# A fused two-block decoder: expert routing from the raw residual, and the last attention sums issued before the last attention values

## The diff under test

1. The router's logits are computed from the transposed residual sum before its normalising (`Y` through `XNT`), with router weights from which their mean over the 128 features has been taken (`RCENT`, whose column sums are made earlier by a matmul with ones, and kept by ScalarE). The largest logit of a token is the same one, as the normalising subtracts the mean and multiplies by a positive number.
2. The shared expert's matmuls move behind the masks: three of four ahead of the experts' matmuls, the last one among them. The one-hot is written in bf16 by the compare itself.
3. For the last pair of heads, the sums go into another bank and are issued ahead of the values; VectorE takes the reciprocal when the sums are there, and then waits for the values. The last feed-forward piece goes behind the last projection, and two of VectorE's feed-forward pieces trade places with the divisions.
4. The 34 unread matmuls ahead of the transposes become 8, 8 and 16 in three places.

```diff
     return t == 0 or i % 2 == 1
 
 
-SINGLE_PS = {name: n + 1 for n, name in enumerate(("kc", "rmsT", "v1", "wsum", "cnT", "xk", "xv", "g", "rt", "us"))}
+SINGLE_PS = {name: n + 1 for n, name in enumerate(("kc", "rmsT", "v1", "wsum", "cnT", "xk", "rc", "xv", "g", "rt", "us"))}
 
 
 CAUSAL_COUNT, causal_made = {}, [0, 0]
...
 FILL = {
     'start': 10, ('qkv', 1): 1, ('stacks', 0): 28, ('stacks', 1): 1, (0, 0, 0): 49, (0, 0, 1): 8, (0, 0, 5): 8,
     ('ffn', 1): 18, ('ffn', 2): 24, ('window', 0): 8, ('to_wide', 0): 8, ('to_wide', 1): 4, ('to_wide', 2): 34,
-    'norm': 34,
+    'sum5': 8, 'logits': 8, 'norm': 16,
 }
 AT_00 = (0, 2, 3, 4)
 AT_01 = (2, 2, 5, 5, 6, 6, 7, 1, 1, 2, 3, 4, 8, 8, 10)
...
         LMAX, LREC = 232, 248
         XREC, LOGMAX, ONEHOT, FIRST = 336, 344, 352, 368
         PAD = 400
+        RSUM, RCENT = 200, 208
         CTX_BLOCK = NT
         FIRST_MAXIMA = (0, 2, 1, 3)
         FIRST_Q_BANK = (0, 7)
...
         def value_bank(c):
 
             return 1 if c == NP - 1 else 5
+
+        def sum_bank(c):
+
+            return 3 if c == NP - 1 else value_bank(c)
 
         def halves(a, part):
 
...
                 for c in range(FFC):
                     ins = mm(bank(t, 0, P), HT[:, t, c * P:c * P + P], W2Q[:, c, :], start=c == 0, stop=c == FFC - 1)
                 ins.then_inc(sig["f_ps"], 1)
+            pe.wait_ge(sig["w_in4"], 16)
+            mm(bank(6, NK * XD, NE), ones[:], weight("router"), start=True, stop=True).then_inc(*single("rc"))
             for k in range(NK):
                 ins = mm(bank(6, k * XD, XD), CNT[:, k * P:k * P + P], weight("xv"), start=True, stop=True)
             ins.then_inc(*single("xv"))
...
                 pe.wait_ge(sig["xsum"], c + 1)
                 for part, one in enumerate((ONE16[:, 0].bitcast(BF16), ONE16[:, 1])):
                     for h in range(2):
-                        ins = mm(PS[h * XD:(h + 1) * XD, value_bank(c), S:2 * S], one, halves(XS[:, c % 2], part)[:, h * S:h * S + S],
+                        ins = mm(PS[h * XD:(h + 1) * XD, sum_bank(c), S:2 * S], one, halves(XS[:, c % 2], part)[:, h * S:h * S + S],
                                  start=part == 0, stop=part == 1, skip_group_check=True)
                 ins.then_inc(sig["den_ps"], 1)
 
             def wide_out(c):
                 pe.wait_ge(sig["oT"], c + 1)
                 for t in range(NT):
-                    ins = mm(bank(7, t * P, P), OT[:, c, t * P:t * P + P], weight("xo")[:, c * P:c * P + P],
-                             start=c == 0 and t == 0, stop=c == NP - 1 and t == NT - 1, skip_group_check=True)
-                if c == NP - 1:
-                    ins.then_inc(sig["y_ps"], 1)
+                    mm(bank(7, t * P, P), OT[:, c, t * P:t * P + P], weight("xo")[:, c * P:c * P + P],
+                       start=c == 0 and t == 0, stop=False, skip_group_check=True)
 
             def wide_ff(i):
 
...
             def wide_ff_out(i):
                 pe.wait_ge(sig["ff"], i + 1)
                 for t in range(NT):
-                    mm(bank(7, t * P, P), FF[:, i, t * P:t * P + P], weight("ff2")[:, i * P:i * P + P],
-                       start=False, stop=False, skip_group_check=True)
+                    ins = mm(bank(7, t * P, P), FF[:, i, t * P:t * P + P], weight("ff2")[:, i * P:i * P + P],
+                             start=False, stop=i == FFC - 1, skip_group_check=True)
+                if i == FFC - 1:
+                    ins.then_inc(sig["y_ps"], 1)
 
             first_wide_q(0)
             for n, step in enumerate(to_wide(1)):
...
                     wide_row(c + 1)
                 if c >= 2:
                     wide_out(c - 2)
-            wide_weigh(NP - 1)
             wide_ff(3)
             wide_sums(NP - 1)
+            wide_weigh(NP - 1)
             wide_ff_out(0)
             wide_ff_out(1)
             wide_out(NP - 2)
             wide_ff_out(2)
+            wide_out(NP - 1)
             wide_ff_out(3)
-            wide_out(NP - 1)
 
 
             pe.wait_ge(sig["px"], NP * NK)
+            keep_warm("sum5", 4)
+            transpose_tiles(Y, 5, "yT_ps", "y5", (1, 1))
+            keep_warm("logits", 4)
+            pe.wait_ge(sig["yT"], 1)
+            pe.wait_ge(sig["rcent"], 1)
+            for t in range(NT):
+                ins = mm(bank(1, t * NE, NE), XNT[:, t * P:t * P + P], sm(RCENT, NE), start=True, stop=True)
+            ins.then_inc(*single("rt"))
             keep_warm("norm", 4)
             transpose_tiles(X, 0, "xT_ps", "x5", (1, 2))
-            pe.wait_ge(sig["xT"], 7)
-            pe.wait_ge(sig["w_in4"], 16)
-            for t in range(NT):
-                ins = mm(bank(1, t * NE, NE), XT[:, t * P:t * P + P], weight("router"), start=True, stop=True)
-            ins.then_inc(*single("rt"))
-            for c in range(4):
-                ins = mm(bank(2 + c // 2, (c % 2) * S, S), weight("ugs")[:, c * P:c * P + P], XT[:], start=True, stop=True)
-            ins.then_inc(*single("us"))
-            keep_warm("chosen", 4)
+            def shared_up(c):
+
+                return mm(bank(2 + c // 2, (c % 2) * S, S), weight("ugs")[:, c * P:c * P + P], XT[:], start=True, stop=True)
+
             pe.wait_ge(sig["oh"], 1)
             for e in range(NE):
                 for t in range(NT):
                     ins = mm(bank(4 + e // 2, (e % 2) * S + t * P, P), OHB[:, t, e:e + 1].to_broadcast([P, P]), identb[:], start=True, stop=True)
                 if e % 2:
                     ins.then_inc(sig["mb_ps"], 1)
+            pe.wait_ge(sig["xT"], 7)
+            for c in range(3):
+                shared_up(c)
             for i in range(2):
                 for part, c in enumerate((i, 2 + i)):
                     for e in range(NE):
...
                             pe.wait_ge(sig["xm"], e // 2 + 1)
                         ins = mm(bank(i, part * S, S), weight("ug")[:, e * 512 + c * P:e * 512 + c * P + P], XM[:, e, :],
                                  start=e == 0, stop=e == NE - 1)
+                    if i == 0 and part == 0:
+                        shared_up(3).then_inc(*single("us"))
                 ins.then_inc(sig["ug_ps"], 1)
                 if i == 0:
                     pe.wait_ge(sig["hs"], 1)
...
             f(KHL[0:64, :], PS[0:64, 7, :], ACT.Copy).then_inc(*did())
             f(KHX[64:128, :], PS[64:128, 7, :], ACT.Copy).then_inc(*did("khi"))
             act.wait_ge(sig["single_ps"], SINGLE_PS["xv"])
-            f(VX[:], bank(6, 0, NK * XD).rearrange("p (k d) -> p k d", k=NK), ACT.Copy).then_inc(*did("xkv"))
+            f(VX[:], bank(6, 0, NK * XD).rearrange("p (k d) -> p k d", k=NK), ACT.Copy).then_inc(*did())
+            act.wait_ge(sig["single_ps"], SINGLE_PS["rc"])
+            f(sm(RSUM, NE), bank(6, NK * XD, NE), ACT.Copy).then_inc(*did("xkv"))
 
 
             def high_parts2(t):
...
             wide_tanh(3)
 
 
+            act.wait_ge(sig["yT_ps"], 1)
+            f(XNT[:], bank(5, 0, S), ACT.Copy).then_inc(*did("yT"))
             copy_xT(7)
             act.wait_ge(sig["single_ps"], SINGLE_PS["us"])
             f(THS[:].rearrange("p c n -> p (c n)"), bank(3), ACT.Tanh, scale=0.5).then_inc(*did("ths"))
...
                 dve.wait_ge(sig["xmx_ps"], n + 1)
                 v.tensor_reduce(NMW[:, c, m:m + 1], bank(1 + n % 2 if n else 3), AX.X, ALU.max, negate=True).then_inc(*did("xmax"))
 
+            def centred_router():
+
+                dve.wait_ge(sig["xkv"], 1)
+                v.scalar_tensor_tensor(out=sm(RCENT, NE), in0=sm(RSUM, NE), scalar=-1.0 / D, in1=weight("router"), op0=ALU.mult,
+                                       op1=ALU.add).then_inc(*did("rcent"))
+
             def wide_norm(c):
 
+                dve.wait_ge(sig["den_ps"], c + 1)
+                if c == NP - 1:
+                    settle()
+                v.reciprocal(XR, bank(sum_bank(c), S, S)).then_inc(*did())
+                settle()
                 dve.wait_ge(sig["pvx_ps"], c + 1)
-                dve.wait_ge(sig["den_ps"], c + 1)
-                v.reciprocal(XR, bank(value_bank(c), S, S)).then_inc(*did())
-                settle()
                 v.tensor_tensor(OT[:, c, :], bank(value_bank(c), 0, S), XR, ALU.mult).then_inc(*did("oT"))
 
             def wide_ff(i):
...
                     wide_low(c + 2)
                 else:
                     wide_ff(c + 2 - NP)
+                if c == NP - 1:
+                    centred_router()
                 if c == 0:
                     for t in range(NT):
                         norm_apply(X, Y, (t,), norms[2, t], "x4")
+            wide_ff(2)
             wide_norm(NP - 2)
-            wide_ff(2)
+            wide_norm(NP - 1)
             wide_ff(3)
-            wide_norm(NP - 1)
             dve.wait_ge(sig["y_ps"], 1)
-            v.tensor_tensor(Y[:], bank(7, 0, S).rearrange("p (t n) -> p t n", t=NT), X[:], ALU.add).then_inc(*did())
```

(11 more changed lines are left out.)

## What the kernel has to compute

```python
def xattn(x, context):                        # 16 heads of 64, context of 512 rows, one key/value head
    xn, cn = layer_norm(x, g, b), layer_norm(context, cg, cb)
    sim = q_heads(xn @ Wq) @ (cn @ Wk).T * 64 ** -0.5
    out = merge(softmax(sim) @ (cn @ Wv)) @ Wo
    h, gate = split(xn @ Wff1)
    return out + silu(gate) * h @ Wff2

def ffn(x):                                   # 8 experts of hidden width 256, and a shared one
    onehot = one_hot(argmax(x @ router.T))
    y = sum_e onehot[:, e] * ((silu(x @ gate_e.T) * (x @ up_e.T)) @ down_e.T)
    return y + silu(x @ w_gate_s.T) * (x @ w_up_s.T) @ w_down_s.T

x = layernorm(x + xattn(x, ctx))              # layernorm: no gain, no bias
x = layernorm(x + ffn(x))
```

## Baseline

| | before |
|---|---|
| median of 3 runs | 212.22 us (211.62 to 213.18) |
| profiled execution, its own time | 212.0 us |
| its span on the slowest core (core 1) | 210.3 us |
| spans of the other cores | 205.6 to 208.2 us |
| mean granted TensorE clock, core 1 | 0.968 |
| the same, the other cores | 0.975 to 0.992 |
| TensorE busy | 180.1 us (86%) |
| VectorE busy | 145.2 us (69%) |

### Its profile

How to read it: one execution, slowest core, us unless ns; L and a number is a source line. 1 busy time by engine, 2 the same in 40 slices (tenths; PEclk the granted TensorE clock), 3 DMA queues, 4 the chain that set the end, 5 groups by cost and what they waited for, 6 DMA issues and landing times.

```text
span 210.3 us, 4369 instructions; the slowest of 8 cores (205.6 to 210.3 us)
## 1 busy us (share of the span) xinstructions
PE 180.1 (86%) x1715; PEld 121.2 (58%) x1715; DVE 145.2 (69%) x362; ACT 87.0 (41%) x175; POOL 84.2 (40%) x110
## 2 busy tenths in 40 slices
PE   4776887877999879999984968999999996999992
PEld 3375565453765557568761324444465675788991
DVE  7589726739868877885677488888898385355163
ACT  3034575152521645836315566877664500100000
POOL 8975423699611020000210277677879711000002
PEclk9999699999999999999999589999999999699999
DMA  5999993000000000000000000000000000000000
GB/s 108 187 293 312 351 344 119 0 3 0 5 3 0 0 2 3 0 3 0 6 0 0 0 0 3 0 0 2 5 0 3 0 0 0 3 0 0 0 3 25
DMA packets 2036, 9.37 MB, mean 45 GB/s; under 512 B 224, under 2 KB 864, under 8 KB 1760
## 3 DMA queue, kind: packets, MB, share of 16 engines
q1 hardware_dynamic: 2016, 9.09, 15.0%
HBM read 8.96 MB, written 0.13 MB: 43 GB/s over the span
## 4 chain that ended last, share of the span: by engine, by line
PE 62%; DVE 23%; ACT 4%; issue 4%; DMA 3%; POOL 1%; SPq 1%; POOLq 0%; DVEq 0%; ACTq 0%
PE PS L970 7%; PE PS L858 6%; PE PS L482 4%; PE PS L848 4%; DMA R<-in_rows 3%; PE PS L849 3%; DVE NMW L1896 3%; PE PS L569 3%; PE PS L985 3%; PE PS L456 2%; DVE NMP L1491 2%; PE PS L874 2%; PE PS L830 2%; PE PS L486 2%; DVE X L1438 2%
## 5 line engine op out<-in xcount | busy, mean ns | idle before, releaser
L1276 POOL TENSOR_TENSOR SM<-SM,powm 128x1 f32<-128x1 f32 (+2 forms) x12 | 7.3, 609 | 57.4 <-DVE SM L1432 57.4
L1896 DVE TENSOR_REDUCE NMW<-PS 128x1 f16<-128x512 f32 x32 | 20.7, 686 | 7.9 <-PE PS L830 7.4
L1217 ACT ACTIVATE AREA<-PS,LN_LIFT 128x512 f32<-128x512 f32 x32 | 20.4, 685 | 7.6 <-PE PS L849 4.6
L1399 POOL TENSOR_TENSOR VP<-VP,AREA 128x512 f32<-128x512 f32 x16 | 20.3, 1272 | 7.4 <-ACT AREA L1217 6.6
L1013 ACT ACTIVATE AREA<-PS,LN_LIFT 128x512 f32<-128x512 f32 (+1 forms) x24 | 14.6, 632 | 20.1 <-PE PS L460 12.9
L412 PE MATMUL PS<-identb 128*128 128x128 bf16 x235 | 17.8, 237 | 2.7 <-POOL identb L1261 2.1
L412 PEld LDWEIGHTS PS<-identb 128*128 128x128 bf16 x235 | 16.4, 108 | 4.2 <-POOL identb L1261 2.1
L1491 DVE TENSOR_REDUCE NMP<-PS 128x4 f16<-128x512 f32 (+2 forms) x24 | 14.3, 625 | 4.4 <-PE PS L429 4.2
L1902 DVE RECIPROCAL V<-PS 128x256 f32<-128x256 f32 x8 | 14.1, 1757 | 2.9 <-PE PS L867 2.6
L858 PE MATMUL PS<-AREA,VX 128*64 128x256 f32 x128 | 15.6, 385 | 0.0
L1395 POOL TENSOR_TENSOR VP<-AREA 128x512 f32<-128x512 f32 x8 | 10.3, 1288 | 11.3 <-ACT AREA L1217 11.3
(11 more groups left out here) (308 smaller groups left out, 413.5 us busy)
## 6 DMA issues: line engine op xcount, KB each, us to landing
W<-in_w SPq DMA_DIRECT2D x1, 3460.0 KB, 27.0
W<-in_w SPq DMA_DIRECT2D x1, 1888.0 KB, 17.7
AREA<-in_convrows SPq DMA_DIRECT2D x1, 768.0 KB, 13.0
AREA<-in_w SPq DMA_DIRECT2D x1, 512.0 KB, 9.6
R<-in_rows SPq DMA_DIRECT2D x1, 512.0 KB, 10.4
W<-in_w SPq DMA_DIRECT2D x1, 416.0 KB, 13.4
W<-in_w SPq DMA_DIRECT2D x1, 259.0 KB, 8.9
W<-in_w SPq DMA_DIRECT2D x1, 256.0 KB, 3.6
```

What stands on the lines that cost most here:

```text
L1217: f(PX[:, c % 2, kt, :], bank(3 + (NK * c + kt) % 2), ACT.Exp, scale=float(XD) ** -0.5, bias=LN_LIFT[:]).then_inc(*did("px"))
L1399: g_.tensor_tensor(XS[:, c % 2], XS[:, c % 2], PX[:, c % 2, kt], ALU.add).then_inc(*did("xadd" if kt == NK - 1 else None))
L1896: v.tensor_reduce(NMW[:, c, m:m + 1], bank(1 + n % 2 if n else 3), AX.X, ALU.max, negate=True).then_inc(*did("xmax"))
```

## Expected

The prediction took the chain from wide attention's last values to the experts as the bound, the slowest core setting the time. Gains of 0.9, 0.35 and just under half of 1.5, less 0.1, made 1.8 us: 210.4 us, range 209.1 to 212.0.

## Timing with the edit

Run time went down by 1.3%.

| | before | after |
|---|---|---|
| median | 212.70 us (211.62 to 213.73, 4 runs) | 209.42 us (208.53 to 210.93, 4 runs) |
| ratio, 95% interval | | 0.9865 (0.9817 to 0.9912) |
| span of the slowest core | 210.3 us (core 1) | 206.8 us (core 7) |
| spans of the other cores | 205.6 to 208.2 us | 203.9 to 205.8 us |
| span, mean over all cores and runs on record | 208.4 us (17 runs, standard error 0.15) | 205.8 us (4 runs, standard error 0.23) |

Executions in which the cores of one die ran longer at a lower clock (three of the kernel before, one of the last experiment) are left out of all comparisons.

A forecast was written before the change was run, and what follows sets the result against it.

The forecast's parts named there:

- Two terms of the sum: Gains at full clock: 0.9 us from last values to residual add, 0.35 us from add to first expert matmul.
- the third, a chance: Behind the add, core 1's 1.5 us lost to the lower clock may vanish; weighed at a little under half.
- The reciprocal runs under the values, TensorE's queue then sets the add; gain 0.9 us.: End of wide attention: reciprocal (1.75 us) runs under 1.95 us of values; TensorE's queue ends near 174.4; gain 0.9 us.
- Choice ready some 4.0 us after the add, masks 1.1, shared work 1.3, last quarter 0.4: 6.8 us against 7.17, gain 0.35 us.: Add to first expert matmul: early logits bring the choice sooner, 6.8 us against core 0's 7.17; gain 0.35 us.
- The shared work stays on TensorE's path; most of the saved wait is only filled by it.: Between add and experts: shared expert's matmuls still occupy TensorE, filling most of the saved wait; gain there 0.35 us.
- Core 1 lost another 1.5 us to the lower clock; this may vanish; a little under half.: Shared work behind the add: core 1's 1.5 us clock loss may vanish as TensorE idles less; weight just under half.
- 0.1 us for the column sums.: Charge of 0.1 us against the gain for the column sums of the router, made earlier.
- The strongest way to the other side: the filler leaves gaps in which the clock falls.: Masks, shared work and first expert matmuls run at half speed on one core, costing over 3 us; time 214.5 us.

The follow-up runs named there:

- the last experiment: The changed kernel without the 8, 8 and 16 unread matmuls around the routing; 212.52 us against 212.06 us before (ratio 0.9989).
- attention part alone: The kernel before with point 3 of the change only; 210.82 us against 213.16 us (ratio 0.9899).
- router part alone: The changed kernel with point 3 undone, so points 1, 2 and 4 only; 210.38 us against 213.16 us (ratio 0.9876).

## Afterwards

### Why the prediction was right, and which terms of its sum were too small

The forecast was 210.4 us (209.1 to 212.0), a gain of 1.8 us; the kernel took 209.42 us against 212.70, a gain of 3.3 us (ratio 0.9865, 0.9817 to 0.9912, so 1.9 to 3.9 us). The forecast counted from 212.22 us, the median known then. The direction and the two shortened waits were right, and the time lies in the range, near its lower end; the gain was 1.5 us larger than forecast, and more weight had been put on a change within 1% (0.50) than on the one over 1% that came (0.42). Two terms of the sum were measured too small, and the third, a chance, came out in full.

**The main cause.** Two waits were shortened, on every core: the last reciprocal (1.76 us), which had stood behind the last values and behind VectorE's last feed-forward piece, now runs beside those values, and the choice of expert is complete 3.56 us after the residual add, not 5.66 us, so that the masks no longer stand behind the shared expert's work, and a quarter of that work goes among the experts. From the last cast of the sums to the add: 7.44 to 6.15 us. From the add to the shared expert's down projection: 14.18 to 13.21 us. Together 2.26 us at full clock. With the attention part alone the first stretch was 6.15 us and the second unchanged; with the router part alone it was the other way round (7.42 to 7.45 us, then 13.21 us). In the two profiled executions the rest of the slowest core's gain is TensorE's lower clock: it took 1.49 us of that core's span before, and no core of the changed kernel had it there.

**"The reciprocal runs under the values, TensorE's queue then sets the add; gain 0.9 us."** The outcome was right: the changed kernel's chain of waits goes through TensorE alone there, without a reciprocal. The size was 1.29 us. The values ended about 0.2 us sooner than reckoned (3.24 us after the start of the last cast, where the sum needs about 3.5), and the six pieces behind them took 2.9 us (1.09 + 4 x 0.45) where 0.5 us each had been charged: the rows of four matmuls have a duration of 0.61 us but start 0.45 us apart. Starts, not durations, price a full queue. The account of the old wait was incomplete: before the change the last sums were done at 171.44 us, and the reciprocal started at 172.34 us, behind the last feed-forward piece in VectorE's own queue. The forecast named the order of sums and values as the lever; the order in VectorE's queue was changed with it, and what each is worth alone was not measured.

**"Choice ready some 4.0 us after the add, masks 1.1, shared work 1.3, last quarter 0.4: 6.8 us against 7.17, gain 0.35 us."** This is the term that was mis-sized most: 3.62 us to the masks' start, then 0.90, 1.35 and 0.33, 6.20 us in all, and the gain 0.97 us. The choice came 0.4 us sooner than reckoned, and the masks held the queue for 0.90 us, not for the 1.07 us of their row.

**"The shared work stays on TensorE's path; most of the saved wait is only filled by it."** Right, though "most" is just over half. The choice came 2.1 us sooner and the down projection only 0.97 us sooner. With the shared work put back ahead of the masks, 0.38 us was left of that; with the logits taken late and the shared work behind the masks, the down projection came 0.92 us later than before. Only both together pay.

**"Core 1 lost another 1.5 us to the lower clock; this may vanish; a little under half."** The lower clock behind the add vanished in the profiled run; one outcome does not say whether the weight was too low. Over the profiles, the old routing (logits from the normalised input, shared work ahead of the masks) had the lower clock behind the add on 1 of 8 cores (kernel before) and on 2 of 8 (attention part alone); the new one on 0 of 24 (the whole change, the router part alone, and the shared work ahead of the masks). With the logits taken late and the shared work behind the masks it was 2 of 8 again, although 20 unread matmuls stood in that wait. That is too few cores to call a rate, but the other end is clear: with the unread matmuls taken out, 8 of 8 cores had it. The Trainium skill ("TensorE: Matmul & The Clock Gate", Part 1) gives TensorE two states, 1.2 GHz when idle and 2.4 GHz when busy. The trace agrees, with six passes of the same work in 2.86 us at a granted clock of 0.50 and in 1.51 us at 1.00.

**"0.1 us for the column sums."** Their matmul costs nothing. From a matmul of the normalised context, 2.4 us ahead of it, to a residual add on VectorE at about 107 us took 35.33 to 35.36 us on all sixteen cores of the two profiles, with the column sums and without.

**"The strongest way to the other side: the filler leaves gaps in which the clock falls."** That gaps bring the clock down is borne out, but with the change's split of 8, 8 and 16 it did not show on any of the eight profiled cores. Without those matmuls the kernel took 212.52 us against 212.06 before (0.9952 to 1.0026): no gain on the slowest core that can be told from none, with the 5.87 us from the add to the first expert matmul grown to 7.25 to 8.02 us. It cost 1.7 to 2.7 us on each core up to the down projection, not over 3. Over all cores and runs the mean span was 207.8 us, 2.0 us over the changed kernel's.

What stays open is part of the 1.0 us between the 2.26 us of the stretches and the 3.3 us of the medians. Averaged over all cores and runs the span fell from 208.4 to 205.8 us, by 2.6 us with a standard error of 0.3. That is 0.3 us more than the stretches give, the size to expect if a few cores in each run lose 1.5 us to the lower clock, but not clear of the noise. The rest is what the slowest core of an execution gained over the mean core. It is not explained: only one execution of each kernel has a trace, and the cores come to the last cast up to 3.2 us apart before the change is ever reached.

### What to carry to other kernels

Where several cores must all be ready, compare stretches between two events on every core: here they repeat to 0.03 us, while medians of four runs left a per cent open. When a chain on a second engine is cut short, what the first engine has queued in front of the result decides how much is kept: moving the choice forward (0.38 us) and getting the shared work out of its way (a loss of 0.92 us by itself) were worth 0.97 us only together. A shorter chain has its own small gaps, and the unread matmuls have to be dealt out again to cover each of them; here that was worth 1.8 of the 2.3 us on the profiled cores.

### What the runs showed of the hardware

- Short gaps were enough for the lower clock here: none was over 0.73 us on core 0 of the kernel without unread matmuls between the transposes and the masks, yet with TensorE busy for 1.20 of 2.50 us the granted clock was 0.58 over the next 4 us. All eight cores had the lower clock there.
- The same program on eight cores meets the lower clock at different places: on the changed kernel, core 7 had 0.67 from 110 to 120 us and 0.82 from 120 to 130 us, core 1 had 0.83 and 1.00, and core 7 reached the last cast 2.9 us later (168.18 against 165.24 us). Windows of core 7, then of core 1:

```profile
110.00:120.00 10.00, 7.06 (x25) 2.77 (x23) 6.09 (x14) 5.31 (x13) 1.65 (x2) 0.67 0.00 0
120.00:130.00 10.00, 8.27 (x46) 3.62 (x44) 7.74 (x13) 6.66 (x13) 6.51 (x6) 0.82 0.01 2
```

```profile
110.00:120.00 10.00, 6.49 (x24) 2.37 (x24) 6.20 (x14) 6.13 (x15) 1.27 (x1) 0.83 0.00 0
120.00:130.00 10.00, 8.52 (x53) 3.83 (x54) 9.15 (x15) 7.24 (x15) 8.45 (x8) 1.00 0.01 2
```

This is one of the places where core 7 fell behind: it was 1.25 us behind core 1 at the residual add just ahead of these windows (108.12 against 106.87 us), and 2.9 us behind at the last cast. That is more than the 2.26 us that the change takes off either of them.
